# WKV element-wise steps on VectorE, a bias matmul over 128 rows, and new orders in a fused RWKV and mixture-of-experts kernel

## What was changed

Six kinds of call get a version on VectorE with the same arithmetic: `xx_low`, `make_g`, `make_d`, `wkv_diff`, `wkv_gate`, `add_out`. VectorE now runs `xx_low`, `make_g` and `wkv_diff` for all 8 units, `wkv_gate` for all but unit 3, `make_d` for all but units 4 and 5, and `add_out` for units 4 and 7; GpSimd keeps the others. ScalarE gets versions of `ln1_norm` (used for unit 2) and `scale_h` (units 3 and 6), and one of `make_xn` that stands unused. The bias operands `be2` and `mask` grow from 16 to 128 rows, `be2` with zeros in the added rows. The lists of calls of all five engines are new, and so is the list of PSUM bank hand-overs.

```diff
-        be2 = sb("be2", [2 * E, C], f32r)
+        be2 = sb("be2", [P, C], f32r)
...
-        mask = sb("mask", [2 * E, 2, 2 * NPAIR], f32r)
+        mask = sb("mask", [P, 2, 2 * NPAIR], f32r)
...
-                    mul(ps, mask[:, b % 2, tile:tile + 1].to_broadcast([2 * E, P]), be2[:, :], start=True, stop=False)
+                    mul(ps, mask[:, b % 2, tile:tile + 1].to_broadcast([P, P]), be2[:, :], start=True, stop=False)
...
         @block.vector
+            def xx_low(u):
+                dve.wait_ge(xx_hi_ready, u + 1)
+                tt(xx_lo[:, :, :], xxx, xx_hi[:, :, :], ALU.subtract).then_inc(xx_lo_ready, 1)
+            def make_g(u):
+                dve.wait_ge(m_ready, 4 * u + 2)
+                tt(kg[:, :, :], kg[:, :, :], mm[:, :, 0:U], ALU.subtract).then_inc(g_ready, 1)
+            def make_d(u):
+                dve.wait_ge(ln_ready, u + 1)
+                tt(kg[:, :, :], kg[:, :, :], sl[:, :, 0:U], ALU.subtract).then_inc(d_ready, 1)
+            def wkv_diff(u):
+                dve.wait_ge(aa_ready, 2 * u + 2)
+                tt(ep[:, 0], vv[:, :, :], aa[:, :, 0:U], ALU.subtract).then_inc(v_used, 1)
+            def wkv_gate(u):
+                dve.wait_ge(v_used, u + 1)
+                dve.wait_ge(sg_ready, 2 * u + 2)
+                tt(ep[:, 0], ep[:, 0], ep[:, 1], ALU.mult).then_inc(y_own, 1)
+            def add_out(m, i):
...
+                tt(zu(m)[:, half], zu(m)[:, half], rc[:, half], ALU.add).then_inc(out_ready, 1)
...
         @block.gpsimd
-            ln1_rstd(0); ln1_norm(0); make_xn(0); scale_h(0); xx_low(0); make_g(0); ln1_rstd(1); ln1_norm(1)
-            make_xn(1); scale_h(1); make_d(0); xx_low(1); send_row(0, 0); send_row(0, 1); send_row(0, 2)
-            send_row(0, 3); send_row(0, 4); wkv_diff(0); ln1_rstd(2); wkv_gate(0); make_g(1); ln1_norm(2)
-            send_row(0, 5); send_row(0, 6); send_row(0, 7); scale_h(2); ln2_rstd(0); send_row(0, 8); make_xn(2)
-            send_row(0, 9); send_row(0, 10); send_row(0, 11); send_row(0, 12); make_d(1); send_row(0, 13)
-            send_row(0, 14); send_row(0, 15); xx_low(2); ln1_rstd(3); wkv_diff(1); ln1_norm(3); wkv_gate(1)
+            ln1_rstd(0); ln1_norm(0); make_xn(0); scale_h(0); ln1_rstd(1); ln1_norm(1); scale_h(1); make_xn(1)
+            send_row(0, 0); send_row(0, 1); send_row(0, 2); send_row(0, 3); send_row(0, 4); send_row(0, 5)
+            send_row(0, 6); send_row(0, 7); send_row(0, 8); send_row(0, 9); send_row(0, 10); send_row(0, 11)
+            send_row(0, 12); send_row(0, 13); send_row(0, 14); send_row(0, 15); ln1_rstd(2); make_xn(2); ln2_rstd(0)
...
         @block.tensor
-            project_r(1, 1); y_transposes(0, 0); y_transposes(0, 1); h_transposes(2, 0); h_transposes(2, 1)
-            logits(2); h2_transposes(0, 0); h2_transposes(0, 1); project_kv(2, 0); project_kv(2, 1)
-            project_kv(2, 2); pair_transposes(0); project_kv(2, 3); h_transposes(3, 0); h_transposes(3, 1)
-            logits(3); pair_experts(0); y_transposes(1, 0); y_transposes(1, 1); pair_transposes(1); ranks(1)
+            project_r(1, 1); y_transposes(0, 0); pair_transposes(0); y_transposes(0, 1); pair_experts(0)
+            pair_transposes(1); h_transposes(2, 0); h_transposes(2, 1); pair_experts(1); pair_transposes(2)
+            logits(2); h2_transposes(0, 0); h2_transposes(0, 1); project_kv(2, 0); project_kv(2, 1); pair_experts(2)
+            h_transposes(3, 0); h_transposes(3, 1); pair_transposes(3); project_kv(2, 2); logits(3)
```

More of the change, by code:

```diff
@@ L153, in rwkv_moe @@
         stored = [sem(f"stored{i}") for i in range(NZ)]
-        consts_ready, hi_split, lo_split, be_hi_ready, be_ready = (sem(n) for n in (
-            "consts_ready", "hi_split", "lo_split", "be_hi_ready", "be_ready"))
+        consts_ready, hi_split, lo_split, be_zeroed, be_hi_ready, be_ready = (sem(n) for n in (
+            "consts_ready", "hi_split", "lo_split", "be_zeroed", "be_hi_ready", "be_ready"))
         ln1_own, ve1_ready, r1_ready, nb1_ready = (sem(n) for n in (
@@ L304, in _ @@
[L304 to L308, removed]
@@ new lines, in _ @@
+            load_pair(2); load_pair(3); load_x(3); store_pair(0); load_pair(4); store_pair(1); store_pair(2)
+            load_pair(5); load_x(4); load_pair(6); store_pair(3); load_pair(7); store_pair(4); load_pair(8)
+            store_pair(5); load_pair(9); store_pair(6); load_pair(10); store_pair(7); load_pair(11); store_pair(8)
+            load_pair(12); store_pair(9); load_pair(13); store_pair(10); load_x(5); load_pair(14); store_pair(11)
+            load_pair(15); store_pair(12); store_pair(13); load_pair(16); load_pair(17); store_pair(14)
@@ new lines, in _ @@
+            store_pair(15); load_pair(18); load_pair(19); store_pair(16); load_pair(20); store_pair(17)
+            load_x_again(0); store_pair(18); load_pair(21); load_x(6); load_pair(22); store_pair(19); store_out(0)
+            load_pair(23); store_pair(20); store_pair(21); store_pair(22); load_x_again(1); store_pair(23)
+            load_pair(24); load_pair(25); store_out(1); load_pair(26); load_x(7); load_pair(27); store_pair(24)
+            load_x_again(2); store_out(2); load_pair(28); store_pair(25); store_pair(26); load_pair(29)
@@ new lines, in _ @@
+            load_pair(30); store_pair(27); load_pair(31); store_pair(28); load_pair(32); store_pair(29)
+            load_pair(33); store_pair(30); load_pair(34); store_pair(31); store_pair(32); load_pair(35)
+            load_pair(36); store_pair(33); load_x_again(3); store_pair(34); load_pair(37); load_pair(38)
+            store_pair(35); store_out(3); load_pair(39); store_pair(36); load_pair(40); store_pair(37)
+            load_pair(41); store_pair(38); load_pair(42); store_pair(39); load_x_again(4); load_pair(43)
@@ new lines, in _ @@
+            pair_experts(11); pair_transposes(12); values(0, 5); project_r(3, 0); pair_experts(12)
+            pair_transposes(13); hidden(1, 0); values(0, 6); pair_experts(13); hidden(1, 1); pair_transposes(14)
+            project_r(3, 1); h_transposes(4, 0); hidden(1, 2); values(0, 7); pair_experts(14); pair_transposes(15)
+            h_transposes(4, 1); hidden(1, 3); logits(4); pair_experts(15); y_transposes(3, 0); y_transposes(3, 1)
+            pair_transposes(16); hidden(1, 4); values(1, 0); pair_experts(16); pair_transposes(17); hidden(1, 5)
@@ new lines, in _ @@
+            values(1, 1); pair_experts(17); pair_transposes(18); project_kv(4, 0); project_kv(4, 1)
+            pair_experts(18); h2_transposes(3, 0); h2_transposes(3, 1); hidden(1, 6); receptance(1, 0); values(1, 2)
+            hidden(1, 7); pair_transposes(19); receptance(1, 1); values(1, 3); pair_experts(19); pair_transposes(20)
+            h_transposes(5, 0); values(1, 4); h_transposes(5, 1); values(1, 5); hidden(2, 0); pair_experts(20)
+            pair_transposes(21); hidden(2, 1); values(1, 6); pair_experts(21); logits(5); hidden(2, 2)
@@ new lines, in _ @@
+            values(2, 4); values(2, 5); values(2, 6); values(2, 7); pair_experts(24); pair_transposes(25)
+            h_transposes(6, 0); h_transposes(6, 1); h2_transposes(4, 0); h2_transposes(4, 1); logits(6)
+            hidden(3, 0); receptance(3, 0); hidden(3, 1); receptance(3, 1); hidden(3, 2); pair_experts(25)
+            pair_transposes(26); project_kv(6, 0); project_kv(6, 1); values(3, 0); hidden(3, 3); values(3, 1)
+            project_kv(6, 2); hidden(3, 4); y_transposes(5, 0); y_transposes(5, 1); pair_experts(26)
@@ new lines, in _ @@
+            h_transposes(7, 0); h_transposes(7, 1); pair_transposes(27); hidden(3, 5); logits(7); values(3, 2)
+            pair_experts(27); pair_transposes(28); ranks(3); hidden(3, 6); values(3, 3); values(3, 4)
+            h2_transposes(5, 0); h2_transposes(5, 1); hidden(3, 7); project_kv(6, 3); pair_experts(28)
+            pair_transposes(29); project_r(6, 0); values(3, 5); project_r(6, 1); hidden(4, 0); pair_experts(29)
+            pair_transposes(30); values(3, 6); values(3, 7); hidden(4, 1); pair_experts(30); pair_transposes(31)
@@ new lines, in _ @@
+            hidden(4, 2); project_kv(7, 0); project_kv(7, 1); hidden(4, 3); pair_experts(31); pair_transposes(32)
+            project_kv(7, 2); project_kv(7, 3); pair_experts(32); y_transposes(6, 0); y_transposes(6, 1)
+            pair_transposes(33); hidden(4, 4); project_r(7, 0); pair_experts(33); pair_transposes(34); hidden(4, 5)
+            values(4, 0); values(4, 1); values(4, 2); values(4, 3); pair_experts(34); h2_transposes(6, 0)
+            h2_transposes(6, 1); pair_transposes(35); hidden(4, 6); values(4, 4); values(4, 5); hidden(4, 7)
@@ new lines, in _ @@
+            pair_experts(35); pair_transposes(36); receptance(4, 0); receptance(4, 1); pair_experts(36)
+            pair_transposes(37); values(4, 6); values(4, 7); project_r(7, 1); pair_experts(37); pair_transposes(38)
+            hidden(5, 0); receptance(5, 0); pair_experts(38); pair_transposes(39); hidden(5, 1); y_transposes(7, 0)
```

(147 more changed lines are left out.)

253 lines of the change are left out of this document (55 added, 198 removed), and 32 rows, old and new, of the table fills.

## What the kernel has to compute

```python
xn = layernorm(x)
# attention side
h   = ln(xn, ln1_w, ln1_b)
xxx = h + (h - shift_by_one_row(h)) * ts
k, v, r = xxx @ Wk.T, xxx @ Wv.T, sigmoid(xxx @ Wr.T)
a   = xn + r * wkv(time_first, k, v)        # log-space recurrence over the 1024 rows
h2  = ln(a, ln2_w, ln2_b)
xxx2 = h2 + (shift(h2) - h2) * ts
a   = a + sigmoid(xxx2 @ Wcr.T) * (relu(xxx2 @ Wck.T)**2 @ Wcv.T)
# expert side: 8 experts, the best 2 of each row
gates = softmax(xn @ Wg + bg)
moe   = sum over the 2 chosen e of gate_e * (xn @ We[e] + be[e])
out = x + a + moe
```

## The kernel as it stood

| what | before |
|---|---|
| time, median of 3 | 599.93 us |
| the profiled execution's own time / its span | 594.21 us / 592.3 us |
| busy: PE, DVE, ACT, POOL | 481.7, 443.0, 324.8, 353.3 us |
| share of the chain that ended last: PE, DVE, issue | 70%, 14%, 9% |
| POOL: differences kg - mm (max), kg - sl (log sum), vv - aa, product ep * ep; 8 of each, 128x1024 | 2.19, 2.27, 2.19, 2.52 us each |
| POOL: first norm, scaling of h, unit's own norm (per instruction; 4, 2 and 4 to a unit) | 0.84, 1.30, 0.63 us |
| start of the first row sent to the experts | 55.60 us |
| TensorE waits, longest sums: on the first norm (POOL), on the bank hand-over without a named releaser | 18.3 us in 2, 15.6 us in 3 |

### Profiler output for the unedited kernel

One profiled execution on the slowest core, in us unless ns is written; L12 is line 12 of the kernel. 1 busy time (PEld: TensorE's weight loads), 2 busy tenths in 40 slices (PEclk: granted clock), 3 DMA queues, 4 the chain that ended last, 5 costly groups with the idle time before them and its releaser, 6 DMA issues.

```text
span 592.3 us, 9013 instructions
## 1 busy us (share of the span) xinstructions
PE 481.7 (81%) x2816; PEld 410.7 (69%) x2816; DVE 443.0 (75%) x950; ACT 324.8 (55%) x483; POOL 353.3 (60%) x284
## 2 busy tenths in 40 slices
PE   0764441687899989999799849997979999999794
PEld 0653331576778968887688738895868888888683
DVE  3669968597777597968999998878734767683635
ACT  2483265455557856777357536672558645543241
POOL 3484987966773298556777863778550481514351
PEclk9986765676799999999899969997989999999898
DMA  8940212223323223443233313241521244533232
GB/s 296 369 146 18 97 37 80 71 85 130 116 99 99 72 64 108 137 147 108 85 130 107 90 36 108 72 142 46 187 90 63 89 151 145 169 91 107 62 107 71
DMA packets 50908, 65.52 MB, mean 111 GB/s; under 512 B 4256, under 2 KB 46128, under 8 KB 50352
## 3 DMA queue, kind: packets, MB, share of 16 engines
q1 hardware_dynamic: 44720, 48.17, 25.1%
q0 software_dynamic: 6144, 16.79, 9.1%
HBM read 34.27 MB, written 30.67 MB: 110 GB/s over the span
## 4 chain that ended last, share of the span: by engine, by line
PE 70%; DVE 14%; issue 9%; ACT 3%; POOL 3%; DMA 1%; SPq 0%; POOLq 0%; ACTq 0%; DVEq 0%
PE bank L438 7%; PE bank L433 5%; PE bank L470 5%; PE bank L452 5%; PE bank L453 5%; PE bank L471 5%; PE bank L454 5%; PE bank L472 5%; PE bank L439 4%; PE bank L440 4%; PE bank L416 4%; PE bank L355 3%; PE bank L356 3%; PE bank L357 3%; PE bank L348 2%
## 5 line engine op out<-in xcount | busy, mean ns | idle before, releaser
L1175 POOL DMA_INDIRECT ye<-yg,slot x64 | 71.3, 1115 | 51.1 <-issue 33.2
L1160 POOL DMA_INDIRECT xg<-xnr,slot x64 | 74.0, 1156 | 40.4 <-issue 29.0
L470 PE MATMUL bank<-w_hi,sq_hi 128*128 128x256 f32 x256 | 74.5, 291 | 2.8 <-DVE sq_lo L1028 2.8
L647 ACT ACTIVATE sq<-bank 128x512 f32<-128x512 f32 x64 | 38.2, 597 | 64.3 <-PE bank L454 61.6
L471 PE MATMUL bank<-w_lo,sq_hi 128*128 128x256 f32 x256 | 72.5, 283 | 0.0
L472 PE MATMUL bank<-w_hi,sq_lo 128*128 128x256 f32 x256 | 72.3, 282 | 0.0
L1026 DVE CAST sq_hi<-sq 128x512 fp32r<-128x512 f32 x64 | 35.6, 556 | 43.2 <-ACT sq L649 38.5
L438 PE MATMUL bank<-w_hi,xgT_hi 128*128 x184 | 64.4, 350 | 0.0
L355 PE MATMUL bank<-xx_hi,w_hi 128*128 128x512 f32 x96 | 45.0, 469 | 21.2 <-issue 15.6
L452 PE MATMUL bank<-x_hi,w_hi 128*128 128x512 f32 x128 | 53.7, 419 | 8.4 <-issue 8.4
L440 PE MATMUL bank<-w_hi,xgT_lo 128*128 x184 | 54.6, 297 | 0.0
(11 more groups left out here) (159 smaller groups left out, 1407.8 us busy)
## 6 DMA issues: line engine op xcount, KB each, us to landing
xp<-xg SPq DMA_DIRECT2D x44, 256.0 KB, 2.9
yg<-yp SPq DMA_DIRECT2D x44, 256.0 KB
xg<-yp SPq DMA_DIRECT2D x2, 2944.0 KB, 14.6
xb<-x SPq DMA_DIRECT2D x8, 512.0 KB, 3.6
ye<-x SPq DMA_DIRECT2D x8, 512.0 KB, 3.6
out<-z SPq DMA_DIRECT2D x8, 512.0 KB, 3.0
ye<-weights SPq DMA_DIRECT2D x2, 1024.0 KB, 6.8
z<-weights SPq DMA_DIRECT2D x1, 1280.0 KB, 8.3
```

The source lines that it names most:

```text
L470: mul(ps, hi, w_hi[:, col], start=(j == 0 and t % 2 == 0), stop=False, skip_group_check=True)
L1160: nc.gpsimd.indirect_dma_start(xg[b % 2], bass.IndirectOffsetOnAxis(slot[:, b % 2, n, t:t + 1], 0), xnu(2 * b + t // TU)[:, t % TU * C:(t ...
L1175: nc.gpsimd.indirect_dma_start(ye[:, n, t, :], None, yg[b % 2], bass.IndirectOffsetOnAxis(slot[:, b % 2, n, row:row + 1], 0)).then_inc(ye_ ...
```

## Timing with the edit

New time over old: 0.915, so faster.

The kernel takes 550.13 us (median of 4 runs, 544.45 to 553.29) where before took 599.13 us in the same comparison: a ratio of 0.915, 95% interval 0.9103 to 0.9196, so 49 us less. The profiled execution of the kernel after, with a span of 551.3 us, is the slowest of the four: 553.29 us, 1.6% above the fastest, and the ratio is formed without it.

What follows compares the result with a forecast made beforehand. TensorE was taken as near full in the loaded middle but waiting in the head on a serial chain and batch 0's row sends. 600 - 15 (head) - 5 (chains) - 6 (bias) + 2 (VectorE) = 576; predicted 575 us, 80% range 555 to 598.

Steps and rivals of the forecast that it cites:

- The bias matmul: All 92 expert tiles on TensorE: 393 ns over 16 rows against 296; 128 rows save up to 9 us, 6 counted.
- The move: Calls from GpSimd to VectorE: WKV chains shorten, 5 us gained; VectorE gains about 57 us of work, 2 us lost.
- 2 us lost in VectorE's waits: VectorE, whole kernel: busy time grows from 443 to 500 us and gives back 2 us in waits.
- the rival that VectorE would saturate from 240 to 420 us: Loaded middle: some 7 us more per unit saturate VectorE, holding TensorE back, ending near 608 us; slower had chance 0.14.
- The 5 us counted for shorter chains: Every WKV chain gets some microseconds shorter; 5 us counted, since TensorE hides most of it after 120 us.
- The head: 60 to 120 us: batch 0's rows out near 82 us, expert pairs pulled forward about 20 us, worth 15.

Runs made afterwards that it cites:

- run 277: Not a run label: the text says that by 120 us TensorE "had run 277 matmuls" in the kernel after, a count of matmuls.

## Review

### Why the prediction was right in direction and wrong in size

The direction was right: 575 us was forecast with a chance of 0.74 for faster. The time, 550.13 us, lies under the range of 555 to 598: 49 us came where 24 were forecast. No single part did it. With the old lists of calls, the bias matmul over 128 rows alone took the kernel from 599 to 586.7 us, moving the 41 calls from GpSimd to VectorE alone to 582.3 us, and both together to 565.4 us: these two make 34 of the 49 us, and the new lists on top of them the other 15. The main cause is that pair: a stall of TensorE around 92 short matmuls went, and 41 calls left GpSimd at no cost in VectorE's busy time, which fell from 443.0 to 434.6 us. The lists need the move: with the calls back on GpSimd the kernel after took 598.5 us, 12 us more than the old lists with the 128-row bias.

**The bias matmul: counted as 6 us, worth 12 to 27 by what else was changed. This is the first failed step.** The prediction took the difference of mean durations, 393 against 296 ns, times 92, which is 9 us, and counted 6. Durations of pipelined matmuls hide what lies between them. By start times a tile of seven matmuls took 1.215 us on the median with 16 bias rows and 0.895 us with 128, because also the matmul behind the bias started late, and the one behind that. From the bias matmul to the tile's last one the 92 tiles took 99.2 us before and 73.7 after, 25.5 us less. With the bias put back to 16 rows in the kernel after, it took 577.7 us, 27.5 more; some 4 us of this arose before the first bias matmul, which leaves some 23 us for the stall. With 64 rows a tile again took 1.218 us, so the cost does not grow with the number of missing rows. The Trainium skill says on its page "TensorEngine Tiling (Array Packing)", section "Key Properties", that a change of tiling mode drains TensorE; the distances of 0.31 and 0.22 us around a 16-row or 64-row matmul, against a median of 0.12 at 128 in the kernel after, agree with it, but no trace here shows the mode itself.

**The move: forecast as 5 us gained and 2 lost, worth some 17 to 21. This is the second.** The prediction charged VectorE with 57 us of new work, 443 to 500 us, and put at nothing what it would get back. In fact VectorE was busy 434.6 us. What it took over costs 48 us (six groups of 2.7 to 9.8 us in the trace after), and 56 us of its other work went. Before, VectorE's instructions often ran long while GpSimd computed: of the eight remainders of the channel mix, subtractions of 128x1024 that the change does not touch, four took 1.20 to 1.22 us and four, all beside GpSimd's work, 2.0 to 3.4; after, all eight took 1.21 to 1.23. A cast of 8 elements took 1.96 us beside a subtraction on GpSimd and 0.17 us on the mean after. Taking each VectorE instruction that overlaps a tensor instruction of GpSimd against the median of those on the same line that do not (lines of over 4 us in all), VectorE lost 57 us so before, 14 after, 13 with the calls moved in the old lists, and 56 when they were put back on GpSimd in the new lists. That last kernel took 598.5 us, as if nothing had been changed. In the kernel before, VectorE and then GpSimd in order of time; below them, the same cast in the kernel after, by line:

```profile
48.07 0.16 DVE L822 FIND_INDEX8 idx<-top,lg 128x8 uint32<-128x8 f32 x1
48.27 1.96 DVE L824 CAST idxf<-idx 128x8 f32<-128x8 uint32 x1
50.27 0.19 DVE L828 TENSOR_TENSOR hot<-vec,idxf 128x32 f32<-128x32 f32 x1
```

```profile
47.85 2.35 POOL L1126 TENSOR_TENSOR xx_lo<-nrm,xx_hi 128x1024 fp32r<-128x1024 f32 x1 [1.87 <-ACT xx_hi L572]
```

```profile
L856 DVE CAST idxf<-idx 128x8 f32<-128x8 uint32 x8 | 1.4, 172 | 0.3
```

The cast ends at 50.23 us, just behind GpSimd's end at 50.20. The Trainium skill, page "SBUF — State Buffer", section "Who interferes with whom", states that a VectorE instruction with two SBUF inputs contends with a GpSimd instruction that reads SBUF, and that copies and casts in a two-port mode are blocked fully until the other ends. The rows agree: the cast ended with GpSimd's instruction, and the subtractions that ran long stood beside one. No term of the prediction allowed for this; instead it counted 2 us lost in VectorE's waits. By the count above 43 us (57 - 14) of VectorE's time came back, and the rival that VectorE would saturate from 240 to 420 us, and the kernel end at 608, did not come: VectorE was busy 155.1 of these 180 us, where before it was 158.4. It did run near full from 317 to 400 us, 78.2 of 83, but TensorE was busy 76.0 us there.

The 5 us counted for shorter chains rested on TensorE hiding most of what is gained after 120 us. It did not. Of the 21 us that the move gave with 128 bias rows in the old lists, 4.4 came ahead of the first bias matmul (121.5 to 117.1 us) and 16.7 between the first and the last, where TensorE's idle time fell from 49.7 to 35.8 us. The move frees GpSimd (351.1 to 257.6 us busy) and VectorE at once; which of the two shortened the chains more, no run separates.

**The head: 15 us forecast; 15 us measured for all the new lists, the head's own share not isolated.** The prediction said that sixteen row sends without other work between them would take some 26 us and end near 82 us instead of 102 or later, and that expert pairs would then fill TensorE's idle time. The last was issued at 77.1 us instead of 104.5, 26.7 us after the first, which came 5 us earlier than before; the first bias matmul started 35 us earlier. In the lists of before with both other changes, the last was issued at 98.1 us and the kernel took 565.4 us, against 550.1 with the new lists. But the new lists differ everywhere, the granted clock is higher with them (0.920 to 0.926 against 0.897 to 0.912), and with the 16-row bias they gave only 4.6 us (582.3 to 577.7), so the 15 us can't be put down to the head alone. A rough estimate of the head's share: by 120 us TensorE had run 277 matmuls, and 236 in the old lists with both other changes; the 41 more, at the 0.172 us a matmul of the stretch that follows (2416 matmuls in 414.7 us), are some 7 us. That the forecast of 15 us equals the 15 of all lists is luck.

**The sum itself.** The prediction added terms as if each were free of the others. The row count gave 12.4 us in the kernel before, 16.9 with the calls moved, 27.5 with the lists changed too. The step from the first to the second is within the noise, as each ratio is known to some 3 us; the third is clear of the first. With the row count alone TensorE's busy time fell by 23.5 us and its idle time rose by 17.2, 13 of them at the bias matmul (8.9 to 21.9 us). In the kernel after, busy time is 39.4 us below before and idle time the same 109 us.

### What to carry to other kernels

Price a matmul in a stream by the start-to-start distances around it, not by its duration: one over 16 rows among matmuls over 128 made its successors late too, and padding it with zero rows took 25.5 us out of these distances. Before charging VectorE with work taken from GpSimd, look for VectorE instructions of one shape with very different durations; those that overlap GpSimd's work show what comes back. When a change has several parts, run them together as well as alone: the bias rows and the move gave 12.4 and 16.8 us alone and 33.7 together, and the lists written for them gave 15 us on top, but lost 12 without the move.

### What the runs showed of the hardware that was not expected

- A matmul over 16 or 64 rows between matmuls over 128 rows made a tile of seven take 1.215 or 1.218 us on the median, instead of 0.895.
- A VectorE cast of 8 elements per partition took 1.96 us while GpSimd formed the difference of two 128x1024 tensors, and 0.17 us on the mean in the kernel after.
- With 41 calls of 48 us more, VectorE's busy time fell from 443.0 to 434.6 us.
